# Halves of the matmul array for small matrices in three networks and one attention of an eight-image kernel

## The chip, the cores and the metric

The kernel runs on one core of a Trainium2 chip. The core has a matrix engine (TensorE, PE in the profile; its loads of the stationary matrix are shown apart as PEld), a vector engine (DVE), an activation engine (ACT), a general engine (POOL) and one that issues transfers and clears semaphores (SP). Each works through its own list of instructions in order; between lists there are only semaphores. The metric is the device time of one execution in microseconds (us), lower is better.

## The reference

Eight images and texts (8 x 164 tokens of 64 numbers) go through four pairs of a token mixer and a feed-forward network, each with a residual: `h = h + part(layernorm(h))`. The parts that the change touches, cut to what matters:

```
# second network (ffn1): a shared linear, then four small attentions with queries and keys
sx = einsum('bsh,ndh->bnsd', x, hl_w) + hl_b
q = einsum('bnsd,neod->bneso', sx, wq); k = einsum('bnsd,nod->bnso', sx, wk)
att = softmax(q . k * 4 + causal) ...

# third network (ffn2, second half = ffn2b): 8 experts, top 2, hidden width 170 each
for e in range(8):
    hh = silu(flat @ w1[e].T) * (flat @ w3[e].T)
    out = out + weights[:, e:e+1] * (hh @ w2[e].T)

# third attention (attn3): 8 heads of 64
q = split_heads(x @ Wq + bq); k = split_heads(x @ Wk + bk); v = ...
scores = filter(q . k / 8); attn = softmax(scores); attn = attn * damping(attn); out = ctx @ Wo + bo

# last network (ffn3): 8 experts, top 2, hidden width 128
xn = layernorm(x) * gamma + beta; logits = xn @ Wr + br
h = gelu(xn @ W1[e] + b1[e]); y = y + (h @ W2[e] + b2[e]) * w[e]
```

Everything is in float32, except a few selections in bfloat16.

## The kernel before

The batch is cut into two streams, s0 and s1, of four images each. A stream has two groups of 328 tokens (`GROUPS = 2`, `COLS = 328`), and a group four tiles of 82 tokens (`U = 4`, `TP = 82`). Each stream goes through nine layers: mamba, ffn0, attn1, ffn1, attn2, ffn2a, ffn2b, attn3, ffn3. A layer has a head (norm of `h`, then the tokens are turned: features on partitions, tokens in the columns, in the tile `xT`) and a main part. The main parts of the two streams take turns, s0 then s1, since they share the PSUM banks (`layer.enter` waits for the semaphores `left` of the main before); the head of one stream runs beside the main of the other.

Each layer is written as one generator per engine, and `take_turns` merges the generators of both streams into one list per engine, by a table of numbers, `TURNS`: so many steps of s0, so many of s1, and so on. This table, and the order of the `yield`s, are all that sets the order. Nothing moves at run time.

A matrix of the tokens has 64 features, and its bias stands as a 65th row: the weights lie in the tile `low` with the bias in row 64 and zeros below, and `xT` has a row of ones at row 64 and zeros below. So a multiplication by such weights uses all 128 rows of the array (L2950, L1301, L2127).

What the change touches:

- **ffn1.** L2104 multiplies by `f1_hlT` (64 columns out), ACT copies the result to rows 0 to 63 of `sxT` (L2187), POOL had cleared rows 64 to 127 (L2073, in the first of the two streams only). Then eight steps of one matmul for queries (`f1_qT`) and one for keys (`f1_kT`), L2127; DVE copies the queries out (L2263), ACT the keys (L2198, with a bias read from a tile). Two banks each, so step i waits for the copy of step i - 2. All must be done before the maxima of the scores (L1849, L1851).
- **ffn2b.** 11 chunks of 128 hidden columns (the last has 80) times 2 groups give 22 steps q. Per step: `hidden(q)`, two matmuls on rows 0 to 63 and rows 64 to 127 (L2759); ACT takes the SiLU of the one (L2817); DVE multiplies it by the other (L2836); `gate(q)` spreads the expert's weight (L2770, bfloat16); DVE multiplies by that (L2846, semaphore `gated`, one step late: L2836 of step q stands before L2846 of step q - 1); `down(q)` adds the product to the output (L2778), group 0 to rows 0 to 63 of the bank `S`, group 1 to rows 64 to 127. PE's order is hidden(q+2), down(q), gate(q+2). hidden(q) waits for L2836 of step q - 2, gate(q) for L2846 of step q - 2.
- **attn3.** `queries_keys(i)`, i from 0 to 7: one matmul for queries and one for keys, each with 128 columns of weights and 328 tokens (L2950); DVE copies the queries out (L3201), ACT the keys (L3085). The first four stand ahead of and between the first scores (L3018 to L3025), the others in the steps that follow.
- **ffn3.** `hidden(q)`, 16 matmuls per stream (8 experts, 2 groups), L1301, into four banks in turn; ACT takes the GELU of each (L1349); the router's logits stand in between (L1311). Then the second product with `f3_W2` (L1325, L1327), for which DVE needs the router's weights; their exponential (L1356) stands behind the last GELU on ACT.
- **Heads.** `turn_tokens` (L612) is a transpose of each tile of 82 tokens, four per group, one record of PE each; ACT copies the result to `xT` (L643, in ffn3 L1339 with scale and bias).
- **Start.** DVE clears rows 64 to 127 of `low` (L463) before SP sends the weights.

## Time and profile before

| what | value |
|---|---|
| three timed runs | 1051.4, 1057.68, 1057.72 us, median 1057.68 |
| profiled execution | 1040.05 us, of which the span of the trace 1038.2 us |
| mean granted clock of TensorE | 0.872 of full |
| PE busy | 848.7 us (82%), 6440 matmul records |
| PEld busy | 490.5 us (47%) |
| DVE busy | 761.3 us (73%), 1826 instructions |
| ACT busy | 445.4 us (43%) |
| POOL busy | 156.6 us (15%) |

A float32 matmul leaves two records on PE, a transpose or a bfloat16 matmul one. The end of a record is modelled, and records overlap, so that a busy PE is not a PE at its peak: the distance from one start to the next says what a matmul costs, and the chain of work that ended last says where that matters.

### The profile page before, as it was taken

To read this page: it belongs to the slowest core of one execution; us is meant where nothing else is said; L and a number is where in the kernel's file an instruction comes from. 1 tells how busy PE (TensorE), PEld (TensorE's weight loads), DVE (VectorE), ACT (ScalarE), POOL (GpSimd) and SP (SyncE) were. 2 spreads that over 40 slices of the span, in tenths; PEclk is the share of its full clock that TensorE was granted. 3 is DMA by queue.
4 is the path that set the end of the run, shared out by engine and by line. 5 is a ranking of instruction groups with operands and counts; after the bars stand their busy time and mean duration, and the time that the engine had idled before them with its cause. 6 is when DMAs were issued, how large, how long until landed. Compare 5 with 4: busy or idle time off the path is not lost.

```text
span 1038.2 us, 17726 instructions
## 1 busy us (share of the span) xinstructions
PE 848.7 (82%) x6440; PEld 490.5 (47%) x6440; DVE 761.3 (73%) x1826; ACT 445.4 (43%) x993; POOL 156.6 (15%) x182
## 2 busy tenths in 40 slices
PE   3677678899888989889766799889988768886986
PEld 1233234533565657457426376533345424552465
DVE  7886686687585881496498665776579986998875
ACT  1652763311412106324442512232248881888532
POOL 1353263110000201001332530000000000000000
PEclk7698698699999999899988899999988586756898
DMA  7100000000000000000000000000000000000000
GB/s 213 60 1 1 0 1 0 1 1 1 1 2 1 1 2 3 1 2 2 3 0 2 0 2 2 1 1 1 1 1 1 1 1 1 1 1 1 1 8 7
DMA packets 2999, 8.53 MB, mean 8 GB/s; under 512 B 1593, under 2 KB 1593, under 8 KB 2721
## 3 DMA queue, kind: packets, MB, share of 16 engines
q1 hardware_dynamic: 2914, 7.41, 2.4%
q8 instruction: 51, 0.84, 0.3%
q14 instruction: 34, 0.28, 0.1%
HBM read 7.08 MB, written 0.34 MB: 7 GB/s over the span
## 4 chain that ended last, share of the span: by engine, by line
PE 52%; DVE 27%; ACT 8%; issue 5%; POOL 1%; DVEq 0%; ACTq 0%; POOLq 0%
PE banks L619 3%; PE banks L1687 3%; PE banks L2759 3%; PE banks L1186 3%; PE banks L2778 3%; PE banks L797 2%; DVE ffn_maxima L1911 2%; DVE attn_e L3232 2%; PE banks L1971 2%; DVE attn_low L3214 2%; ACT L3329 2%; DVE attn_peak L3224 2%; PE banks L1301 2%; DVE attn_e L3219 2%; DVE attn_e L3241 2%
## 5 line engine op out<-in xcount | busy, mean ns | idle before, releaser
L599 POOL TENSOR_TENSOR sums<-sums,neg_half 82x4 f32<-82x4 f32 x44 | 45.0, 1033 | 535.2 <-DVE sums L556 535.2
L732 POOL TENSOR_TENSOR mamba_drive<-mamba_spread_b,mamba_dtx 128x328 f32<-128x328 f32 x64 | 56.6, 888 | 58.2 <-ACT mamba_spread_b L890 28.5
L1015 DVE TENSOR_TENSOR_SCAN mamba_state<-banks,mamba_drive 128x328 f32<-128x328 f32 x64 | 53.4, 835 | 12.1 <-issue 6.1
L797 PE MATMUL banks<-mamba_prod,p_embed 128*128 128x328 f32 x128 | 49.5, 472 | 4.1 <-DVE mamba_y L1006 3.6
L1998 ACT ACTIVATE ffn_probs<-banks 82x984 f32<-82x984 f32 x32 | 30.6, 983 | 45.3 <-PE banks L1860 45.0
L619 PE MATMUL banks<-p_embed 128*32 128x256 f32 x168 | 48.4, 414 | 0.8 <-ACT mamba_hid L921 0.5
L3329 ACT ACT_TABLE_LOAD x23 | 29.5, 1283 | 34.6 <-DVEq L367 15.9
L1687 PE MATMUL banks<-low,xT 128*82 128x512 f32 x64 | 35.2, 690 | 11.0 <-issue 9.4
L2817 ACT ACTIVATE ffn2b_act<-banks 128x328 f32<-128x328 f32 (+1 forms) x44 | 19.4, 443 | 54.8 <-PE banks L2759 54.8
L1911 DVE TENSOR_REDUCE ffn_maxima<-banks 82x4 f32<-82x328 f32 x64 | 38.6, 660 | 3.8 <-PE banks L1872 3.3
L890 ACT ACTIVATE mamba_spread_b<-banks 128x328 f32<-128x328 f32 x64 | 28.3, 442 | 29.7 <-PE banks L768 29.7
L3115 ACT ACTIVATE attn_e<-attn_e,attn_peak 128x164 f32<-128x164 f32 x96 | 40.0, 421 | 0.3
L2836 DVE TENSOR_TENSOR ffn2b_hh<-ffn2b_act,banks 128x328 f32<-128x328 f32 (+1 forms) x44 | 21.7, 495 | 25.0 <-PE banks L2759 18.6
L774 PE MATMUL banks<-mamba_bc_parts,p_narrow_scan 96*128 96x328 bf16 x64 | 21.6, 338 | 21.0 <-DVE mamba_prod L1024 17.9
L2759 PE MATMUL banks<-ffn2a_x2T,p_rest 64*128 64x328 f32 (+1 forms) x176 | 36.6, 493 | 1.8 <-DVE ffn2b_hh L2836 1.4
L643 ACT ACTIVATE xT<-banks 64x328 f32<-64x328 f32 x24 | 10.4, 435 | 62.8 <-PE banks L612 62.5
L2979 PE MATMUL banks<-p_embed,attn_e 100*128 100x100 f32 x96 | 20.6, 341 | 19.1 <-DVE attn_e L3232 19.1
L2778 PE MATMUL banks<-ffn2b_hh,p_rest 128*64 128x328 f32 (+1 forms) x88 | 33.5, 471 | 2.8 <-DVE ffn2b_hh L2846 2.7
L2995 PE MATMUL banks<-attn_e,attn_vals 100*64 100x164 f32 x128 | 20.6, 410 | 17.6 <-DVE attn_e L3260 17.3
L898 ACT ACTIVATE banks<-mamba_dt,A 128x326 f32<-128x326 f32 x64 | 34.0, 530 | 1.5 <-DVE mamba_state L1015 1.5
L2093 POOL TENSOR_TENSOR ffn_ov<-ffn_ov,ffn_nonzero 82x128 f32<-82x128 f32 x32 | 14.6, 474 | 125.5 <-DVE ffn_ov L2275 125.4
L1668 POOL TENSOR_TENSOR attn_scale<-attn_scale,neg_half 82x8 f32<-82x8 f32 x16 | 26.5, 1659 | 39.1 <-DVE attn_scale L1783 39.1
(438 smaller groups left out, 2309.2 us busy)
## 6 DMA issues: line engine op xcount, KB each, us to landing
p_rest<-p_rest_dram SPq DMA_DIRECT2D x1, 2476.0 KB
low<-p_low_rest_dram SPq DMA_DIRECT2D x1, 1524.5 KB
patches<-p_patches_dram SPq DMA_DIRECT2D x3, 288.0 KB, 3.5
p_pairs<-p_pairs_dram SPq DMA_DIRECT2D x1, 514.0 KB
...
```

Of the source, the lines that this page charges most:

```text
L599: pool.tensor_tensor(sums, sums, half, ALU.pow).then_inc(rstd_ready, 1)
L619: pe.matmul(bank[96:128, 0:256].rearrange("p (a b) -> p a b", a=2), w.ident[:, 0:32], w.ident[:, :].unsqueeze(1).broadcast_to([128, 2, 128 ...
L732: pool.tensor_tensor(drive[:, q % 3, :], spread_b[:, q % 3, :], dtx[:, g, :], ALU.mult).then_inc(drive_ready, 1)
L797: pe.matmul(S[:, 0:COLS], w.ident[:, :], prod[:, q % 3, :], start=(q % QG == 0), stop=(q % QG == QG - 1)).then_inc(y_sum, 1)
L898: act.activation(decay_bank(q).rearrange("p (b t) -> p b t", b=G)[:, :, 1:], dt[:, g, :].rearrange("p (b t) -> p b t", b=G)[:, :, 1:], ACT ...
L1015: dve.tensor_tensor_scan(state[:, q % 3, :], decay_bank(q), drive[:, q % 3, :], 0.0, ALU.mult, ALU.add).then_inc(scanned, 1)
L1687: pe.matmul(ps[2 * (i % 3) + c][0:TP, :], xT[:, g, u * TP:(u + 1) * TP], wt[:, :, :].rearrange("p h n -> p (h n)"), start=True, stop=True) ...
L1911: last = dve.tensor_reduce(out, both[:, :, :, (0, TP)[t]:(TP, W3)[t]], X, ALU.max)
L2759: last = pe.matmul(ps[2 * (q % 2) + i][0:CHUNKS2[c], 0:COLS], w.f2_w13[half, 128 * c:128 * c + CHUNKS2[c]], x2T[half, g, :], start=True, s ...
L2778: pe.matmul(S[g * D:(g + 1) * D, 0:COLS], w.f2_w2T[0:CHUNKS2[c], c, :], hh[0:CHUNKS2[c], q % 4, :], start=(c == 0), stop=(c == NC - 1)).th ...
L3115: last = act.activation(head, head, ACT.Exp, bias=peak[:, j, m:m + 1], accum_out=total[:, j, m:m + 1])
L3329: act.preload_act_table_set(name)
```

## The change

Four things, and what follows from them.

1. **Row halves.** A matrix of 64 features now uses 64 rows of the array, and two such stand side by side: in ffn1 and attn3 the queries on rows 0 to 63 and the keys on rows 64 to 127 (`f1_qkT`, `a3_Wqk`), in ffn3 the experts in pairs (`f3_W1`). The two matmuls of a pair write different banks. The tokens must lie on both halves for that: `turn_twice` turns each tile twice, with ordinary matmuls, to columns 0 to 63 and 64 to 127.
2. **Column halves.** In ffn1 the product with `f1_hlT` is made twice, to the lower and the upper half of the bank, so that ACT fills all of `sxT`, and POOL's clearing of it is gone. In ffn2b `down` now takes both groups of a chunk together, and waits for both; the order is written anew.
3. **Kept twice.** attn3 still needs `xT` with its row of ones for the values. So ACT writes `xT_twice` (128 rows) and then `xT` (64 rows) for each group.
4. **Biases.** What was the 65th row is now a bias operand of ACT's copy of the keys, of its GELU, and of DVE's copy of the queries; for the router's logits it is one matmul of one row per group.

`TURNS` was changed to fit. The weights moved from `low` to `rest`; `low` is narrower by 3072 columns. The core of the diff, first the new function:

```diff
+def turn_twice(pe, w, bank, src):
+
+    for u in range(U):
+        for half in range(2):
+            last = pe.matmul(bank[half * D:(half + 1) * D, u * TP:(u + 1) * TP], src[:, u, :], w.ident[0:TP, 0:TP],
+                             start=True, stop=True)
+    return last
...
     # ffn3, tensor
-        def hidden(q):
-            g, e = q // 8, q % 8
+        def hidden(c):
+            g, q = c // 4, 2 * c
             pe.wait_ge(xT_ready, g + 1)
             if q >= 4:
-                pe.wait_ge(hid_ready, q - 3)
-            pe.matmul(ps[q % 4][:, 0:COLS], w.f3_W1[:, e, :], xT[:, g, :], start=True, stop=True
-                      ).then_inc(h_ps, 1)
+                pe.wait_ge(hid_ready, q - 2)
+            for half in range(2):
+                rows = slice(half * D, (half + 1) * D)
+                pe.matmul(ps[(q + half) % 4][:, 0:COLS], w.f3_W1[rows, c % 4, :], xT[rows, g, :], start=True, stop=True
+                          ).then_inc(h_ps, 1)
...
+            pe.matmul(ps[4 + g][0:TP, 0:U * 8].rearrange("p (u e) -> p u e", u=U), w.ones_row[:, 0:TP],
+                      w.f3_br[:, :].unsqueeze(1).broadcast_to([1, U, 8]), start=True, stop=False)
...
     # ffn3, scalar
-            act.activation(hid[:, e, g, :], ps[q % 4][:, 0:COLS], ACT.Gelu).then_inc(hid_ready, 1)
+            act.activation(hid[:, e, g, :], ps[q % 4][:, 0:COLS], ACT.Gelu, bias=w.f3_b1[:, e:e + 1]
+                           ).then_inc(hid_ready, 1)
...
     # ffn1
-            pool.memset(sxT[D:128, :, :], 0.0).then_inc(filled, 1)
...
-            pe.matmul(ps[g][0:D, 0:COLS], w.f1_hlT[:, :], xT[:, g, :], start=True, stop=True)
+            for half in range(2):
+                pe.matmul(ps[g][half * D:(half + 1) * D, 0:COLS], w.f1_hlT[:, :], xT[:, g, :], start=True, stop=True)
...
-            for wt, bank, copied, done in ((w.f1_qT, i % 2, q_ready, q_ps), (w.f1_kT, 2 + i % 2, k_ready, k_ps)):
-                if i >= 2:
-                    pe.wait_ge(copied, i - 1)
-                pe.matmul(ps[bank][:, 0:COLS], wt[:, n, :], sxT[:, g, :], start=True, stop=True).then_inc(done, 1)
+            if i >= 2:
+                pe.wait_ge(q_ready, i - 1)
+                pe.wait_ge(k_ready, i - 1)
+            for half, done in enumerate((q_ps, k_ps)):
+                rows = slice(half * D, (half + 1) * D)
+                pe.matmul(ps[2 * half + i % 2][:, 0:COLS], w.f1_qkT[rows, n, :], sxT[rows, g, :],
+                          start=True, stop=True).then_inc(done, 1)
...
     # ffn2b, tensor
-        def down(q):
-            c, g = q // GROUPS, q % GROUPS
-            if q == 0:
+        def down(c):
+            if c == 0:
                 layer.enter(pe)
-            pe.wait_ge(gated, q + 1)
-            pe.matmul(S[g * D:(g + 1) * D, 0:COLS], w.f2_w2T[0:CHUNKS2[c], c, :], hh[0:CHUNKS2[c], q % 4, :],
-                      start=(c == 0), stop=(c == NC - 1)).then_inc(y_ps, 1)
+            pe.wait_ge(gated, GROUPS * (c + 1))
+            for g in range(GROUPS):
+                pe.matmul(S[g * D:(g + 1) * D, 0:COLS], w.f2_w2T[0:CHUNKS2[c], c, :],
+                          hh[0:CHUNKS2[c], (GROUPS * c + g) % 4, :],
+                          start=(c == 0), stop=(c == NC - 1)).then_inc(y_ps, 1)
...
-        for q in range(Q):
-            if q + 2 < Q:
-                hidden(q + 2)
-                yield
-            down(q)
-            yield
-            if q + 2 < Q:
-                gate(q + 2)
-                yield
+        for c in range(NC):
+            for q in range(GROUPS * (c + 1), min(GROUPS * (c + 2), Q)):
+                hidden(q)
+                yield
+                gate(q)
+                yield
+            down(c)
+            yield
...
     # attn3
-            for wt, bank, done in ((w.a3_Wq, q_bank(i), q_ps), (w.a3_Wk, q_bank(i) + 1, k_ps)):
-                pe.matmul(ps[bank][:, 0:COLS], wt[:, 2 * c:2 * c + 2, :].rearrange("p h k -> p (h k)"),
-                          xT[:, g, :], start=True, stop=True).then_inc(done, 1)
+            for half, done in enumerate((q_ps, k_ps)):
+                rows = slice(half * D, (half + 1) * D)
+                pe.matmul(ps[q_bank(i) + half][:, 0:COLS], w.a3_Wqk[rows, c, :], st.xT_twice[rows, g, :],
+                          start=True, stop=True).then_inc(done, 1)
...
+            act.activation(st.xT_twice[:, g, :], st.side[:, 0:COLS], ACT.Copy).then_inc(xT_ready, 1)
+            act.activation(xT[0:D, g, :], st.side[0:D, 0:COLS], ACT.Copy).then_inc(xT_ready, 1)
...
-            act.activation(kf[:, i // 4, i % 4, :], ps[q_bank(i) + 1][:, 0:COLS], ACT.Copy).then_inc(k_ready, 1)
+            act.activation(kf[:, i // 4, i % 4, :], ps[q_bank(i) + 1][:, 0:COLS], ACT.Identity,
+                           bias=w.a3_bk[:, i % 4:i % 4 + 1]).then_inc(k_ready, 1)
...
-            dve.tensor_scalar(qf[:, i // 4, i % 4, :], ps[q_bank(i)][:, 0:COLS], 0.125, None, ALU.mult).then_inc(q_ready, 1)
+            dve.tensor_scalar(qf[:, i // 4, i % 4, :], ps[q_bank(i)][:, 0:COLS], w.a3_bq[:, i % 4:i % 4 + 1], 0.125,
+                              ALU.add, ALU.mult).then_inc(q_ready, 1)
```

What stands in a row on PE in the ffn2b of s1, at the place where the tokens of s0 are turned for attn3 (`ffn2a_x2T` with `p_rest` is `hidden`, `ffn2a_gateT` is `gate`, `ffn2b_hh` is `down`, `p_embed,xn` the turning; the shape is that of the output). Before:

```order
L2759 MATMUL banks<-ffn2a_x2T_268,p_rest 128x328 x2
L612 MATMUL banks<-p_embed,xn 64x82 x4
L2778 MATMUL banks<-ffn2b_hh,p_rest 64x328
L2770 MATMUL banks<-ffn2a_gateT_269,p_narrow_rest 128x328
L2759 MATMUL banks<-ffn2a_x2T_268,p_rest 128x328 x2
L2778 MATMUL banks<-ffn2b_hh,p_rest 64x328
L2770 MATMUL banks<-ffn2a_gateT_269,p_narrow_rest 128x328
```

And now, of the changed kernel (its own line numbers):

```order
L2776 MATMUL banks<-ffn2a_x2T_268,p_rest 128x328 x2
L2787 MATMUL banks<-ffn2a_gateT_269,p_narrow_rest 128x328
L624 MATMUL banks<-p_embed,xn 64x82 x8
L2795 MATMUL banks<-ffn2b_hh,p_rest 64x328 x2
L2776 MATMUL banks<-ffn2a_x2T_268,p_rest 128x328 x2
L2787 MATMUL banks<-ffn2a_gateT_269,p_narrow_rest 128x328
L2776 MATMUL banks<-ffn2a_x2T_268,p_rest 128x328 x2
```

The two `down` of a chunk stand together behind the second gate, and the turning, now eight matmuls, moved from behind a hidden to behind a gate.

The second place is PE at the end of s1's attn3 (`p_rest,attn_kf`), where ffn3 of s0 goes on (`xT` with 128x328 out is `hidden`, 82x8 the logits) and the tokens of s1 are turned for their ffn3. Before:

```order
L3009 MATMUL banks<-p_rest,attn_kf 82x64 x4
L1301 MATMUL banks<-xT,low 128x328
L1311 MATMUL banks<-low,xT 82x8 x8
L1301 MATMUL banks<-xT,low 128x328 x6
L612 MATMUL banks<-p_embed,xn 64x82 x4
L1301 MATMUL banks<-xT,low 128x328 x6
L612 MATMUL banks<-p_embed,xn 64x82 x4
```

And now:

```order
L3032 MATMUL banks<-p_rest,attn_kf 82x64 x4
L1325 MATMUL banks<-p_rest,ones_row 82x32
L1328 MATMUL banks<-low,xT 82x8 x4
L1325 MATMUL banks<-p_rest,ones_row 82x32
L1328 MATMUL banks<-low,xT 82x8 x4
L1316 MATMUL banks<-xT,p_rest 128x328 x6
L624 MATMUL banks<-p_embed,xn 64x82 x8
L1316 MATMUL banks<-xT,p_rest 128x328 x6
L624 MATMUL banks<-p_embed,xn 64x82 x8
```

One of the four early hidden matmuls moved ahead of the end of attn3, each group of logits has a bias matmul before it, and each turning has eight matmuls for four transposes. The order on DVE and ACT is as it was, but for ACT's four added copies to `xT_twice`, each right ahead of its copy to `xT`.

## Rows read from the trace of the kernel before

**Rows 1.** Page, part 4: shares of the chain that ended last, by engine.
```profile
PE 52%; DVE 27%; ACT 8%; issue 5%; POOL 1%; DVEq 0%; ACTq 0%; POOLq 0%
```
**Rows 2.** Stretches: length, busy us (count) per engine, granted clock, DMA share, GB/s.
```profile
50.00:60.00 10.00, 7.47 (x30) 3.45 (x31) 8.85 (x16) 6.83 (x16) 6.99 (x9) 1.00 0.01 2
...
740.00:750.00 10.00, 10.00 (x44) 3.48 (x42) 5.25 (x13) 2.66 (x6) 0.00 (x0) 1.00 0.01 2
...
820.00:830.00 10.00, 6.43 (x28) 3.45 (x30) 9.90 (x23) 7.74 (x22) 0.00 (x0) 0.50 0.00 0
```
**Rows 3.** Timeline, ffn2b of s1: start, length, engine, line, tiles, records [idle before].
```profile
741.27 0.82 PE L2759 MATMUL banks<-ffn2a_x2T,p_rest 64*128 64x328 f32 x4
...
742.03 0.77 PE L2778 MATMUL banks<-ffn2b_hh,p_rest 128*64 128x328 f32 x2
742.14 0.44 ACT L2817 ACTIVATE ffn2b_act<-banks 128x328 f32<-128x328 f32 x1 [1.25 <-PE banks L2759]
742.68 0.49 DVE L2836 TENSOR_TENSOR ffn2b_hh<-ffn2b_act,banks 128x328 f32<-128x328 f32 x1 [0.79 <-PE banks L2759]
...
742.73 0.31 PE L2770 MATMUL banks<-ffn2a_gateT,p_narrow_rest 96*128 96x328 bf16 x1
...
742.97 0.82 PE L2759 MATMUL banks<-ffn2a_x2T,p_rest 64*128 64x328 f32 x4
743.09 0.49 DVE L2846 TENSOR_TENSOR ffn2b_hh<-ffn2b_hh,banks 128x328 f32<-128x328 f32 x1
...
743.72 0.77 PE L2778 MATMUL banks<-ffn2b_hh,p_rest 128*64 128x328 f32 x2
```
**Rows 4.** Timeline, ffn2b of s0, where PE waited for DVE.
```profile
701.29 0.49 DVE L2846 TENSOR_TENSOR ffn2b_hh<-ffn2b_hh,banks 128x328 f32<-128x328 f32 x1
...
701.84 0.77 PE L2778 MATMUL banks<-ffn2b_hh,p_rest 128*64 128x328 f32 x2
```
**Rows 5.** Timeline, end of attn3 of s1: pairs in column halves at full clock.
```profile
976.56 0.50 PE L2995 MATMUL banks<-attn_e,attn_vals 100*64 100x164 f32 x4
976.99 0.50 PE L2999 MATMUL banks<-attn_e,attn_vals_rest 64*64 64x164 f32 x4
```
**Rows 6.** Timeline, ffn1 of s0: queries and keys, and DVE beside them.
```profile
354.96 9.29 PE L2127 MATMUL banks<-ffn_sxT,low 128*128 128x328 f32 x32 [0.23 <-DVE ffn_sx L2252]
...
360.01 0.42 DVE L561 TENSOR_TENSOR xn<-xn,sums 82x256 f32<-82x256 f32 x1 [0.19 <-POOL sums L599]
...
364.92 0.39 PE L1849 MATMUL banks<-ffn_kT,ffn_qT 32*82 32x82 f32 x8 [0.67 <-DVE ffn_qT L2263]
```
**Rows 7.** Timeline, start of attn3 of s0.
```profile
759.76 2.44 PE L2950 MATMUL banks<-xT,low 128*128 128x328 f32 x8 [0.30 <-PE banks L2801]
...
766.80 0.41 DVE L3210 TENSOR_SCALAR attn_low<-attn_mag 128x492 f32<-128x492 f32 x1
```
**Rows 8.** Timeline, start of attn3 of s1.
```profile
870.63 2.53 PE L2950 MATMUL banks<-xT,low 128*128 128x328 f32 x4 [0.30 <-PE banks L3009]
...
878.88 0.40 DVE L3210 TENSOR_SCALAR attn_low<-attn_mag 128x492 f32<-128x492 f32 x1
...
881.78 0.76 PE L612 MATMUL banks<-p_embed,xn 82*64 82x82 f32 x4 [2.70 <-DVE xn L561]
```
**Rows 9.** Timeline, GELUs of ffn3: four in s0 back to back, sixteen in s1.
```profile
980.77 1.45 ACT L1349 ACTIVATE ffn_hid<-banks 128x328 f32<-128x328 f32 x4
...
1009.21 7.93 ACT L1349 ACTIVATE ffn_hid<-banks 128x328 f32<-128x328 f32 x16
```
**Rows 10.** Timeline, two activations of mamba in a row, with a bias from a tile.
```profile
38.34 0.53 ACT L873 ACTIVATE mamba_rest<-banks,p_scan 128x328 f32<-128x328 f32 x1
...
38.76 0.53 ACT L871 ACTIVATE mamba_expo<-banks,p_scan 128x328 f32<-128x328 f32 x1
```
**Rows 11.** The chain in order of time, ffn2b of s1: start, length, what.
```profile
734.92 0.40 PE banks L612 x4
```
**Rows 12.** Timeline, start of the program: DVE behind the last weights' landing.
```profile
17.24 0.22 DVE L482 TENSOR_SCALAR low<-low 65x128 f32<-65x128 f32 x1 [0.32 <-DMA low<-p_low_mamba_dram]
```

84 lines of the change are left out of this document (46 added, 38 removed), and 4 rows, old and new, of the table TURNS.

## The prediction

> **What bounds the kernel now.** I read the chain that ended last first, since PE's 82% busy share alone says little. The chain is PE for 52% and DVE for 27% [rows 1], so a matmul taken away counts only in those stretches where PE carries it. Then I read the timeline of each stretch that the change touches, to see what the next instruction waits for.
>
> Do halves run side by side at all? The kernel has both sorts already. In ffn2b four records of 64 rows, two matmuls in row halves, take 0.75 us from their start to the start of what follows, here gate 742.73, hidden 742.97, down 743.72; the two records of one `down` take 0.70 (742.03 to 742.73) [rows 3]. So the second of a row pair is nearly free. In attn3 four records in column halves at full clock stand 0.43 from the next group [rows 5], where their streams one after another would be longer: a record of 328 columns in a row of eight costs 2.44 / 8 = 0.305 [rows 7], one of 164 about half, four of them 0.61. So column halves overlap too. The change makes pairs of 16 (ffn1) + 22 (ffn2b) + 16 (attn3) + 16 (ffn3) = 70 couples, and takes some 70 x 0.58 = 41 us from PE, with 9.29 / 16 = 0.58 for one matmul [rows 6]. The question is how much of it the chain gives back.
>
> **ffn2b, 76 us for both streams, the largest place.** The period of one step q is 743.72 - 742.03 = 1.69, so 3.38 per chunk [rows 3]. The gaps add up to a loop: hidden starts 741.27, SiLU 742.14 (+0.87), DVE's first product 742.68 (+0.54), DVE's second, of the step before, 743.09 (+0.41), `down` 743.72 (+0.63), gate +0.70, next hidden +0.24: 3.39 for two steps [rows 3]. Where PE really waited, `down` started 0.55 behind the start of DVE's product (701.29 to 701.84) [rows 4], so the 0.63 has 0.08 of slack: PE's own work (0.75 + 0.70 + 0.24 = 1.69) and the loop (3.31) are nearly equal. In the new order PE goes hidden, gate, hidden, gate, down pair. PE's work falls to 2 x 0.75 + 2 x 0.24 + 0.72 = 2.70. But the second gate waits for the product of its chunk's first half, and the down pair and the next hidden stand behind it on PE: hidden 0.87, 0.54, 0.41, 0.55 to the gate, 0.24 to the down pair, 0.70 to 0.75 to the next hidden, 3.31 to 3.36. So the work goes away and the wait for DVE takes its place: 0.05 per chunk, 22 chunks, -1.1 (at best -1.8). The turning of s0's tokens now stands between that gate and the pair, where nothing hides it, and has sixteen records for four. Four cost 0.40 [rows 11]; sixteen in two columns are eight slots, 0.8: +0.4 twice, +0.8. Sum for ffn2b -0.3. Bounds: -15 if only PE's work counted (3.39 - 2.70, 22 times), +13 if column halves ran in turn (0.61 on the loop, 22 times, less the gain).
>
> **ffn1.** In s0 PE runs sixteen matmuls without a break, 9.29, and the scores start at 364.92 [rows 6]. Eight pairs with two banks each make a loop of 0.87 to the copy, 0.53 for ACT's copy with a bias [rows 10] and about 0.05 back, 1.45 for two pairs, 0.73 each: 5.8. But DVE's copies of the queries stand among the norm of s1, of which the last part ends at 360.4, held by POOL [rows 6], with four copies behind it. Those go at 0.41 to 0.73 each: end near 362.9, -2.0. Bounds 0 and -3.5 (9.29 - 5.8). In s1 the same copies stand among the tail of s0 on DVE, which the chain follows there, so I take nothing. The doubled product with `f1_hlT` runs in column halves: +0.1. The clearing by POOL that is gone lies beside DVE's copies, nothing.
>
> **attn3.** s0: the first two steps take 2.44 [rows 7], as pairs 2 x 0.61 to 2 x 0.75, -1.1, and the two that follow give some more; but DVE has the norm of s1 to do before its first `attn_low` at 766.80 [rows 7], a good 6 us of work of its own in the 7. I take -0.7, bounds 0 and -2, less 0.1 for the bias operand of ACT's copy: -0.6. [...] A pair saves 1.2 there and about 0.5 in each of the next two steps; the first `attn_low` at 878.88 [rows 8] comes 1.6 earlier, since POOL's root for the norm stands before it. Against that the turning of ffn3's tokens, on the chain at 881.78 with 0.76 for four records at the low level [rows 8], becomes eight slots of 0.15: +0.5. Sum -1.1, bounds 0 and -2.5. The other eight steps lie beside DVE, which is 99% busy there (9.90 of 10) [rows 2]: nothing. The added copies to `xT_twice` come before anybody waits: nothing, bound +0.5 each, twice.
>
> **ffn3.** Here ACT takes over. Sixteen GELUs take 7.93 in s1, 0.50 apart, held by PE; four that stand ready go (1.45 - 0.44) / 3 = 0.34 apart [rows 9]. With a bias from a tile two activations start 38.76 - 38.34 = 0.42 apart and take 0.53 for 0.44 [rows 10]. With four banks, a pair may start when both GELUs of the pair two before are done: 0.87 + 0.42 + 0.53 + 0.06 = 1.88 for two pairs, 0.94 each, against 1.15 for two matmuls now. Followed through from 1009.21, the last GELU ends at 1016.6 for 1017.1: -0.5 in s1. In s0 the turning of s1's tokens waits for DVE in the middle of the run: -0.4. Bias matmuls of the logits, four, in the shadow of the table load. Bounds for both: +1 and -4.
>
> **Start.** DVE clears less, but stands idle behind a transfer at 17.24 [rows 12]: nothing, bound 1 either way, as the large transfers start earlier.
>
> **Sum.** -0.3 - 2.0 + 0.1 - 0.6 - 1.1 - 0.9 = -4.8 against the profiled execution: 1040.05 to 1035.3. The three timed runs lie 11.4 to 17.7 above it, from something that the trace doesn't show. If it is the lower clock, PE carries more of them and the pairs give more back (0.63 for 0.305 a record). I add 1.5 for that and carry the rest of the distance to the median unchanged: 1057.7 - 6.3 = 1051.4.
>
> [...]
>
> **Rivals.**
> - *PE's saving reaches the end* in ffn2b too. PE's share of the chain speaks for it [rows 1], the 0.08 of slack against it. ffn2b -15 in place of -0.3, the rest at its better bounds: about -25, 1033. All 41 us: 1017. Together 8%.
> - *The timed runs are more bound by PE than the profile*, so that ffn1, attn3 and ffn3 give their better bounds (-3.5, -4.5, -4) and ffn2b -2: -14, 1044. 20%.
> - *Column halves run in turn* in the down pair. Against it: 0.43 for four records [rows 5]. -6 + 13: 1065. 6%.
> - *The clock falls in ffn2b*, the other side. PE's activity there drops from 1.69 per step to 1.35 of 1.66. At the low level a record costs 0.33 more [rows 7, 8], with two slots of hidden, two of down and half of one for the gate on the loop +1.5 a chunk, +32 for all. It decides from about 60% of the stage on, where +19 outweighs the gains and passes 1%. For it: with 6.43 of 10 busy the clock was at 0.50; against: with 7.47 busy in mamba it was 1.00 [rows 2], and ffn2b keeps more. 6%, 1075. [...]
> - *The edits do nothing to the end*, as the norm on DVE and POOL sets each head anyway: 1057, 10%.
>
> The forecast itself, a gain of 2 to 10, has 50%. One per cent, 10.6 us, is about what a measurement of this kernel can tell from no change. Faster by more: the first two rivals and an edge of the forecast, 0.30. Slower by more: the clock and a part of the column halves, 0.10. Within 1%: 0.60. The range 1036 to 1064 leaves out most of the first rival and the clock.
>
> **What would show it.** Right: the two streams of ffn2b still take about 3.3 per chunk with PE idle before the second gate, waiting for DVE; ffn1's scores of s0 start about 8.0 behind its first pair, not 10.0; GELUs about 0.47 apart; PE busy some 35 to 40 us less while the span gives 5. Wrong: a chunk at 2.8, or at 3.9; a granted clock below 1.00 in ffn2b; an order of DVE's waits in attn3 that moves by more than 2.

## The result, and the profile after

The changed kernel takes 1067.42 us (median of 3 runs, 1065.7 to 1072.05), against 1057.68 before: ratio 1.020, 95% interval 1.014 to 1.026. The forecast was 1051.4 with a range of 1036 to 1064. The time lies outside it and on the other side. All ratios here leave disturbed, longer executions out, so a ratio and a pair of medians need not say quite the same; the profiled executions of e4 and e7 below are of that kind, with over 20 us lost before ffn1, and only steps within them are read. The profiled execution of the changed kernel took 1072.05 us with a span of 1069.2, for 1040.05 and 1038.2. These lie 31.0 apart where the ratio is worth some 21, so that part of the shifts below is the luck of these two executions.

The page of the changed kernel, the row of granted clock in 40 slices and the shares of the chain:

```profile
PE 871.9 (82%) x6552; PEld 507.1 (47%) x6552; DVE 760.1 (71%) x1826; ACT 450.7 (42%) x997; POOL 155.7 (15%) x181
...
PEclk8698698699989999999796999999855755567555
...
PE 53%; DVE 17%; issue 15%; ACT 7%; POOL 1%; DVEq 0%; ACTq 0%; POOLq 0%
```

The same row of clock in the page of the kernel before:

```profile
PEclk7698698699999999899988899999988586756898
```

The last nine slices, the rest of attn3 and ffn3, are 755567555 for 586756898. The mean granted clock fell from 0.872 to 0.814. PE, which was to be busy 35 to 40 us less, is busy 23 us more (871.9 for 848.7), since what it saves by pairs (1.37 for 2.44 in attn3 at full clock) it loses by the clock (3.00 for 1.65 a tile in ffn3, below).

To see where the time went I matched DVE's instructions of the two traces one to one. Each figure is how much later the same instruction starts than in the kernel before, in us; the times on the left are those of before.

| at (before) | place | after | ffn2b alone (e1) | ffn3 alone (e3) | ffn1 + ffn2b (e5) | whole rows (e9) | before on 64 rows (e10) |
|---|---|---|---|---|---|---|---|
| 358 | ahead of ffn1 s0 | +2.0 | +9.0 | +3.7 | +1.6 | +7.4 | +7.7 |
| 373 | behind its scores | +0.1 | +9.0 | +3.7 | -0.4 | +5.5 | +7.7 |
| 500 | ffn1 s1, tail | -0.6 | +9.0 | +3.7 | -1.1 | +4.7 | +7.6 |
| 516 | | +3.3 | +9.0 | +3.7 | +2.9 | +8.6 | +7.6 |
| 668 | ffn2a s1 | +4.6 | +8.2 | +3.6 | +4.2 | +9.7 | +6.9 |
| 762 | ffn2b done | -1.3 | +2.6 | +7.4 | -1.5 | +4.3 | +7.9 |
| 777 | attn3 s0, head | -1.3 | +2.6 | +7.4 | -1.5 | +4.6 | +7.6 |
| 792 | | +1.5 | +4.9 | +7.4 | -1.5 | +6.7 | +14.2 |
| 870 | attn3 s1, head | +2.3 | +5.7 | +6.7 | -2.2 | +3.0 | +17.9 |
| 900 | | +5.4 | +5.6 | +7.5 | -1.4 | +2.9 | +25.0 |
| 963 | attn3 s1, tail | +5.4 | +5.5 | +6.7 | -1.4 | +2.5 | +25.0 |
| 979 | ffn3 s0, first product | +9.9 | +8.2 | +11.2 | +0.8 | +6.5 | +33.6 |
| 1009 | its second product done | +24.7 | +8.9 | +12.8 | +1.1 | +10.3 | +54.1 |
| end | | +31.0 | +8.9 | +20.8 | +3.9 | +17.8 | +68.6 |

The column "after" tells the case. Up to 777 the change is 1.3 ahead: -1.9 in ffn1 of s0, +3.9 between 500 and 516, -5.9 between 668 and 762, and +2.6 elsewhere. Then it loses 3.6 in attn3 of s0, 3.1 in that of s1, 19 from there to the end of the second product of s0, and 6.3 in s1. (In attn1, from 280 to 358, which no kernel here changes, some executions lose 7 us or more and others nothing: hence 9.0, 7.4, 7.7 in the first row of the table. The clock there differs from one execution to the next: from 330 to 340 it is 0.50 in e1, e9 and e10, and 1.00 in the kernel before, the changed kernel and e5. Steps within a column are to be read, not its level.)

The execution of before is a lucky one at the end as well. From 963 on the seven kernels that keep ffn3 as it was, without filler there (e1, e2, e5, e11, e12, e13, e14), lose 3.3 to 7.9 against it. Of the 25.6 that the changed kernel loses there, some 18 to 22 are left for its ffn3; e3, with the change of ffn3 alone, loses 14.1.

**ffn3.** The page gives the second product as one group; the timeline shows its token tiles one by one. Changed kernel, PE, first in s0 and then in s1:

```profile
1003.59 2.50 PE L1344 MATMUL banks<-p_rest,ffn_hid 128*82 128x64 f32 x16
...
1006.59 2.50 PE L1344 MATMUL banks<-p_rest,ffn_hid 128*82 128x64 f32 x16
...
1039.95 1.39 PE L1344 MATMUL banks<-p_rest,ffn_hid 128*82 128x64 f32 x16
...
1041.60 1.39 PE L1344 MATMUL banks<-p_rest,ffn_hid 128*82 128x64 f32 x16
1044.12 0.52 PE L1342 MATMUL banks<-bias,ones 3*82 3x512 bf16 x1 [1.14 <-DVE ffn_prod L1125]
1044.57 2.50 PE L1344 MATMUL banks<-p_rest,ffn_hid 128*82 128x64 f32 x16
```

Kernel before, the same tiles of s0:

```profile
992.36 1.39 PE L1327 MATMUL banks<-p_rest,ffn_hid 128*82 128x64 f32 x16
994.12 0.38 PE L1325 MATMUL banks<-bias,ones 3*82 3x512 bf16 x1 [0.37 <-DVE ffn_prod L1112]
994.42 1.39 PE L1327 MATMUL banks<-p_rest,ffn_hid 128*82 128x64 f32 x16
...
996.07 1.39 PE L1327 MATMUL banks<-p_rest,ffn_hid 128*82 128x64 f32 x16
```

The change doesn't touch these matmuls. Where nothing is waited for, a tile starts 3.00 behind the last (1006.59 - 1003.59) for 1.65 before (996.07 - 994.42). It takes 2.50 in 14 of 16 tiles; before it is 1.39 in all 16. The granted clock is 0.50 from 1005 to 1025 there, for 1.00 from 990 to 1005 before.

**attn3.** Stretches of 10 us (length, busy us and count by engine, granted clock), the changed kernel:

```profile
740.00:750.00 10.00, 8.38 (x44) 3.04 (x44) 5.41 (x12) 2.66 (x6) 0.00 (x0) 1.00 0.00 0
776.00:786.00 10.00, 10.00 (x53) 5.93 (x50) 7.92 (x17) 6.76 (x24) 0.00 (x0) 0.50 0.00 0
888.00:898.00 10.00, 10.00 (x51) 5.59 (x50) 9.06 (x20) 7.27 (x25) 0.00 (x0) 0.50 0.00 0
```

and the kernel before:

```profile
776.00:786.00 10.00, 10.00 (x79) 6.90 (x78) 9.93 (x23) 8.96 (x29) 0.00 (x0) 1.00 0.01 2
888.00:898.00 10.00, 10.00 (x74) 6.73 (x72) 9.93 (x23) 8.49 (x28) 0.00 (x0) 0.97 0.01 2
```

PE is busy 10.00 of 10 in all four. Before, the clock rises there to 1.00, PE gets through 79 records and DVE is the bound (9.93). After, it stays at 0.50, PE gets through 53, and DVE waits. A share of busy time doesn't tell these apart; the clock and the count do. In the changed kernel the clock is at 0.50 from 768 to 833 without a break; before it is 1.00 from 776 to 790.

**ffn1**, answering to [rows 6], PE of the changed kernel:

```profile
356.97 1.37 PE L2143 MATMUL banks<-ffn_sxT,p_rest 64*128 64x328 f32 x8 [0.46 <-DVE ffn_sx L2269]
359.37 1.38 PE L2143 MATMUL banks<-ffn_sxT,p_rest 64*128 64x328 f32 x8 [1.03 <-DVE ffn_qT L2280]
...
364.99 0.39 PE L1867 MATMUL banks<-ffn_kT,ffn_qT 32*82 32x82 f32 x8 [0.71 <-DVE ffn_qT L2280]
```

8.02 from the first pair to the scores, for 9.96.

**ffn2b**, answering to [rows 3, 4], one chunk of s1 in the changed kernel:

```profile
743.07 0.82 PE L2776 MATMUL banks<-ffn2a_x2T,p_rest 64*128 64x328 f32 x4
...
743.83 0.31 PE L2787 MATMUL banks<-ffn2a_gateT,p_narrow_rest 96*128 96x328 bf16 x1
743.94 0.44 ACT L2834 ACTIVATE ffn2b_act<-banks 128x328 f32<-128x328 f32 x1 [1.86 <-PE banks L2776]
...
744.07 0.82 PE L2776 MATMUL banks<-ffn2a_x2T,p_rest 64*128 64x328 f32 x4
744.47 0.50 DVE L2853 TENSOR_TENSOR ffn2b_hh<-ffn2b_act,banks 128x328 f32<-128x328 f32 x1 [1.40 <-ACT ffn2b_act L2834]
744.88 0.49 DVE L2863 TENSOR_TENSOR ffn2b_hh<-ffn2b_hh,banks 128x328 f32<-128x328 f32 x1
...
745.43 0.31 PE L2787 MATMUL banks<-ffn2a_gateT,p_narrow_rest 96*128 96x328 bf16 x1 [0.54 <-DVE ffn2b_hh L2863]
...
745.67 0.77 PE L2795 MATMUL banks<-ffn2b_hh,p_rest 128*64 128x328 f32 x4
...
746.38 0.82 PE L2776 MATMUL banks<-ffn2a_x2T,p_rest 64*128 64x328 f32 x4
```

The chunk takes 3.31, and the second gate waits 0.54 for DVE.

### The profile page after: what moved, and what is told of

The parts are those of the page before. It is cut to its first block, busy times and chain, and to the rows that moved or that the text cites. A ratio compares the mean times of both kernels' runs of the same rounds, so it can differ in the third digit from the quotient of the medians.

```text
span 1069.2 us, 17952 instructions
## 1 busy us (share of the span) xinstructions
PE 871.9 (82%) x6552; PEld 507.1 (47%) x6552; DVE 760.1 (71%) x1826; ACT 450.7 (42%) x997; POOL 155.7 (15%) x181
## 4 chain that ended last, share of the span: by engine, by line
PE 53%; DVE 17%; issue 15%; ACT 7%; POOL 1%; DVEq 0%; ACTq 0%; POOLq 0%
PE banks L1705 3%; PE banks L632 3%; PE banks L1344 3%; PE banks L2776 3%; PE banks L1199 3%; PE banks L810 2%; DVE ffn_maxima L1929 2%; PE banks L1989 2%; PE banks L1863 1%; PE banks L1547 1%; PE banks L2795 1%; PE banks L1878 1%; PE banks L1998 1%; PE banks L787 1%; PE banks L2787 1%
## 5 line engine op out<-in xcount | busy, mean ns | idle before, releaser
L1125 DVE TENSOR_TENSOR ffn_prod<-banks,ffn_hot 82x512 f32<-82x512 f32 x32 | 21.9, 686 | 24.0 <-PE banks L1344 19.2
L1344 PEld LDWEIGHTS banks<-p_rest,ffn_hid 128*82 128x82 f32 x256 | 34.9, 246 | 6.5 <-issue 6.5
L1344 PE MATMUL banks<-p_rest,ffn_hid 128*82 128x64 f32 x256 | 37.8, 337 | 0.0
L2853 DVE TENSOR_TENSOR ffn2b_hh<-ffn2b_act,banks 128x328 f32<-128x328 f32 (+1 forms) x44 | 21.7, 495 | 21.2 <-ACT ffn2b_act L2834 17.8
```

Source lines behind the costliest of these rows:

```text
L1344: last = pe.matmul(o[0:TP, e * D:(e + 1) * D], hid[:, e, g, u * TP:(u + 1) * TP], w.f3_W2[:, e, :], start=False, stop=(e == 7))
```

## Experiments: which part of the change costs

The parts can be built one by one. Each kernel below is the kernel before plus the named parts.

> The kernel before with the new order of ffn2b alone (column halves in down, with its own numbers of turns). In the changed kernel's trace the stretch from the start of ffn2b to its end, both streams, was 5.9 us shorter than before. Theory 1 (the gain of ffn2b is real, and the loss of the whole comes from a lower clock in ffn3): about 1052, a gain of 4 to 7, granted clock in ffn3 as before. Theory 2 (the stages pass their gains on as losses wherever they stand, the clock falls later for any edit): 1057 or more.

Measured: 1050.11 us, ratio 1.005 (1.001 to 1.008), so theory 1's gain of 4 to 7 did not come, nor a loss like that of the whole change. ffn2b gives 5.6 between 668 and 762, as in the whole change, but the run gives 3.1 back in attn3 s0 between 777 and 807, whose code is that of before: 2.62 at 777, 5.69 at 807. ffn2b's part is no large loss, and its gain is not kept.

> The changed kernel with ffn3 as it was: hidden matmuls one by one on all 128 rows with the bias as a row, transposes in its head, no bias matmul for the logits. ffn1, ffn2b and attn3 keep their changes. To make room, one small tile lies in space that is unused at its time. [...] Theory 2 (the loss comes from attn3's lower clock, which ffn3 only inherits): the second product still at 3.01, time about 1067.

Measured: 1058.49 us, ratio 1.011 (1.005 to 1.016). The second product of ffn3 is at 1.39 in all 16 tiles. The two attn3 stages lose 3.6 (777 to 870) and 2.5 (870 to 900), for 3.6 and 3.1 in the changed kernel. Against the changed kernel this is worth 0.009 of the time, some 9 us. My first theory, that ffn3's pairs by themselves leave the clock low for the second product, gave 15 to 20 for that, an estimate.

> The kernel before with the change of ffn3 alone. Theory 1: second product at 3.01 per tile of tokens in most of both streams, 10 to 20 slower than before, about 1070. Theory 2 (inherited from attn3): second product at 1.65, 1057 or a little less.

Measured: 1065.27 us, ratio 1.020 (1.015 to 1.026), though the profile shows s0's tiles all at 1.39 and only five of s1 at 2.50, one at 1.94. ffn3's part by itself costs as much as the whole change, in time; the parts do not add up, since e2 without it costs 0.011. Together with e2: the loss sits in ffn3 and attn3.

## Experiments: filler

`spare` is the kernel's own filler, matmuls of 256 columns on all 128 rows whose result nobody reads. e4 is the changed kernel with one of them, of 32 columns of weights, behind each of the 16 tiles of ffn3's second product; it only adds work.

> [...] Theory 1 (the clock): the filler brings the granted clock up in ffn3, a tile takes about 2.1 for 3.01, and the kernel is 5 to 15 faster than the changed one. Theory 2 (work and waits of ffn3 itself): 7 to 14 slower.

```
             last.then_inc(y_ps, 1)
+            spare(pe, w, st.side, 1)
             yield
```

Measured: ratio 1.011 (1.004 to 1.018), for 1.020 (1.014 to 1.026) without it. The intervals overlap; the profiles bear the difference out, with 16.1 lost from 963 to the end for 25.6. Work was added and the time went down. The tiles of s0 show the moment at which the clock comes back (0.50 from 1024 to 1031, 0.98 from 1034 to 1041):

```profile
1026.78 2.50 PE L1344 MATMUL banks<-p_rest,ffn_hid 128*82 128x64 f32 x16
1030.77 2.50 PE L1344 MATMUL banks<-p_rest,ffn_hid 128*82 128x64 f32 x16
1034.53 1.39 PE L1344 MATMUL banks<-p_rest,ffn_hid 128*82 128x64 f32 x16
1036.73 1.39 PE L1344 MATMUL banks<-p_rest,ffn_hid 128*82 128x64 f32 x16
```

With the filler a tile takes 2.20 at full clock, so it costs 0.55 where 1.65 was possible, and saves 0.8 against 3.00. From its start to that of the next matmul the filler takes 0.54 at full clock (1035.85 to 1036.39) and 0.99 at 0.50 (1029.21 to 1030.20), which is 9 to 16 for 16 tiles; the 2.1 a tile and the 7 to 14 of theory 2 rest on a lower estimate of mine that no run shows.

> The changed kernel with two filler matmuls (256 columns, result unused) behind each of the pairs 2 to 7 of ffn3's first product. Nothing is left out. Theory (TensorE idles between the pairs, and the clock falls before the second product): the filler takes the idle place, GELU still sets the step at 0.42 us, the second product of both streams starts at full clock and stays there: 16 of 16 tiles at 1.39 with a period of 1.65, about 12 us shorter in the window of the second product of s0 than the changed kernel, ratio to before 1.005 to 1.01. Rival (the clock falls within the second product itself, by its own waits on VectorE): the tiles stay at 2.50 in the main, and the filler brings under 3 us.

```
         for c in range(2, 4 * GROUPS):
             hidden(c)
+            spare(pe, w, st.side, 2)
             yield
```

Measured: 1063.19 us, ratio 1.015 (1.009 to 1.022). All 16 tiles run at 1.39, 1.65 apart but for one, as the theory had it. The total is worse than the 1.005 to 1.01 of the forecast: the second product of s1 starts 21.1 behind the start of the last tile of s0, for 15.3 in the changed kernel, so the filler doesn't fit wholly beside GELU, and attn3's two losses (2.8 between 777 and 792, 3.1 between 870 and 900) are still there.

> The kernel before with the same one filler matmul behind each token tile of ffn3's second product that the changed kernel was given. Nothing is left out. Theory (filler helps only by keeping the clock up, and before has it at 1.00 there already): no gain, 0.998 to 1.003, second product at 1.39 us in all 16 tiles, period 1.65. Rival (filler helps by something else, or costs its 0.1 to 0.2 us in each of 32 tiles): the ratio is off by the same -0.009 as in the changed kernel, or +0.003 to +0.006.

The diff is that of e4, on the kernel before. Measured: 1056.56 us, ratio 1.006 (1.001 to 1.011), all 16 tiles at 1.39 but 2.20 apart. The rival's +0.003 to +0.006 is what came, at its edge: where the clock is up already, filler is only a cost. So what it gave in e4 came by the clock.

## Experiments: overlap or rows

What lowers the clock? My first theory was that pairs side by side leave PE idle for longer.

> The changed kernel with ffn3's experts in another order: in each half of 4 matmuls the weights and tokens lie on one half of the rows, so neighbours can no longer run side by side; the instructions, their sizes, their waits and the half rows are as in the changed kernel, and nothing is left out of the computation. Theory (side-by-side pairs leave TensorE idle for longer between the steps that GELU sets, and the granted clock falls to 0.50 there): here the clock stays at 1.00 more often, and more than the 2 of 16 token tiles of the second product of s0 run at 1.39; the period of a tile is 1.65 against 3.01 us where it does; ratio to the kernel before about 1.01, some 9 us under the changed kernel. Rival (half the rows at work, not the overlap, or the wait of 1.14 us before s1's product is what lowers the clock): 12 or more of the 16 tiles stay at 2.50, and the time is that of the changed kernel, ratio 1.02.

```
-            for half in range(2):
-                rows = slice(half * D, (half + 1) * D)
-                pe.matmul(ps[(q + half) % 4][:, 0:COLS], w.f3_W1[rows, c % 4, :], xT[rows, g, :], start=True, stop=True
+            for j in (q % 8, q % 8 + 1):
+                rows = slice(j // 4 * D, (j // 4 + 1) * D)
+                pe.matmul(ps[j % 4][:, 0:COLS], w.f3_W1[rows, j % 4, :], xT[rows, g, :], start=True, stop=True
                           ).then_inc(h_ps, 1)
```

Measured: 1083.89 us, ratio 1.035 (1.027 to 1.044), and all 16 tiles at 2.50. The theory fell, and further than the rival had it: PE is busy for longer with the same work (884.6 for 871.9) and the mean clock is lower still (0.808 for 0.814). Overlap is worth something (0.015 of the time, with the changed kernel's 1.020 beside it), and so the next suspect is the matmuls themselves. Those use 64 rows. The kernel before used all 128, 65 with weights and bias and zeros below, and the trace writes such a matmul as 128*128 [rows 7].

> The changed kernel with one thing altered in two places: the first product of ffn3 and the queries and keys of attn3 use all 128 rows of the weights and of the twice-kept tokens instead of rows 0:64 and 64:128 in turn. Each result is then the sum of two experts' (of query and key) products, so the output is not the reference's; count, columns, waits and order of the instructions are those of the changed kernel. Theory (matmuls on half the rows are what keeps the granted clock low: e6, without side-by-side pairs but on half rows, was slower still, and filler on whole rows restored the clock): in attn3 of both streams the clock reaches 1.00 in the stretch around 775 to 785 and 888 to 898 as in the kernel before, the two losses of 2.8 and 2.7 us are gone, 16 of 16 tiles of ffn3's second product run at 1.39 us, and the ratio to the kernel before is 0.995 to 1.002. Rival (half rows have nothing to do with it; what counts is the new order of the waits, the biases in ScalarE or the doubled turning): clock at 0.50 in the same places, at most 4 of 16 tiles at 1.39, ratio 1.015 to 1.035.

```
-                pe.matmul(ps[(q + half) % 4][:, 0:COLS], w.f3_W1[rows, c % 4, :], xT[rows, g, :], start=True, stop=True
+                pe.matmul(ps[(q + half) % 4][:, 0:COLS], w.f3_W1[:, c % 4, :], xT[:, g, :], start=True, stop=True
...
-                pe.matmul(ps[q_bank(i) + half][:, 0:COLS], w.a3_Wqk[rows, c, :], st.xT_twice[rows, g, :],
+                pe.matmul(ps[q_bank(i) + half][:, 0:COLS], w.a3_Wqk[:, c, :], st.xT_twice[:, g, :],
```

> The kernel before with only the 65th row (the biases) left out of the first product of ffn3 and of the queries and keys of attn3, so that these matmuls use rows 0:64; the output lacks these biases. Nothing else changes, no pair lies side by side. Theory (half rows lower the clock): the second product of ffn3 falls to 2.50 us a tile in most of the 16 tiles (14 to 16 in the changed kernel and e6), attn3 stays at 0.50 around 776 to 786, and the ratio is 1.02 to 1.035. Rival (something else of the change lowers the clock): all 16 tiles at 1.39, clock 1.00 around 776 to 786, ratio 0.998 to 1.002.

```
-            pe.matmul(ps[q % 4][:, 0:COLS], w.f3_W1[:, e, :], xT[:, g, :], start=True, stop=True
+            pe.matmul(ps[q % 4][:, 0:COLS], w.f3_W1[0:D, e, :], xT[0:D, g, :], start=True, stop=True
...
-                pe.matmul(ps[bank][:, 0:COLS], wt[:, 2 * c:2 * c + 2, :].rearrange("p h k -> p (h k)"),
-                          xT[:, g, :], start=True, stop=True).then_inc(done, 1)
+                pe.matmul(ps[bank][:, 0:COLS], wt[0:D, 2 * c:2 * c + 2, :].rearrange("p h k -> p (h k)"),
+                          xT[0:D, g, :], start=True, stop=True).then_inc(done, 1)
```

Measured, one against the other on one chip: whole rows put into the changed kernel, 1.003 (0.998 to 1.008), just above the forecast; 64 rows for 128 in those matmuls of the kernel before, with the same count of instructions, the same columns and the same order, 1102.6 us, 1.050 (1.043 to 1.056), more than forecast. The rows that e10 leaves out are the one with the bias and 63 of zeros. By themselves they cost nothing: at full clock the first eight records of attn3 s0 take 2.44 with 64 rows as with 128. The stretches around the head of attn3 s0, e10:

```profile
782.00:792.00 10.00, 10.00 (x42) 5.82 (x40) 8.11 (x17) 5.08 (x17) 0.00 (x0) 0.50 0.00 0
786.00:796.00 10.00, 10.00 (x37) 5.52 (x35) 5.93 (x14) 5.03 (x17) 0.00 (x0) 0.50 0.00 0
```

the same eight records, then in ffn3 a stretch that holds the whole second product of s0, one of its tiles, the hidden matmuls of s1 and the last tile, e10:

```profile
767.69 2.44 PE L2950 MATMUL banks<-xT,low 64*128 64x328 f32 x8 [0.30 <-PE banks L2801]
1031.00:1055.00 24.00, 24.00 (x138) 19.57 (x136) 11.67 (x22) 2.15 (x4) 0.00 (x0) 0.50 0.02 5
1052.73 2.50 PE L1327 MATMUL banks<-p_rest,ffn_hid 128*82 128x64 f32 x16
1062.16 13.48 PE L1301 MATMUL banks<-xT,low 64*128 64x328 f32 x24
1097.19 2.50 PE L1327 MATMUL banks<-p_rest,ffn_hid 128*82 128x64 f32 x16
```

the same hidden matmuls in the kernel before:

```profile
1009.79 6.86 PE L1301 MATMUL banks<-xT,low 128*128 128x328 f32 x24 [2.36 <-ACT ffn_hid L1349]
```

and e9, then its tiles of ffn3's second product, in s0 and s1:

```profile
786.00:796.00 10.00, 8.76 (x71) 6.07 (x69) 9.71 (x22) 9.15 (x29) 0.00 (x0) 0.97 0.00 0
```

```profile
1001.30 1.39 PE L1344 MATMUL banks<-p_rest,ffn_hid 128*82 128x64 f32 x16
...
1029.33 1.39 PE L1344 MATMUL banks<-p_rest,ffn_hid 128*82 128x64 f32 x16
1031.77 2.08 PE L1344 MATMUL banks<-p_rest,ffn_hid 128*82 128x64 f32 x16
1034.36 2.50 PE L1344 MATMUL banks<-p_rest,ffn_hid 128*82 128x64 f32 x16
```

In e10 the clock is 0.50 in both stretches and all the 16 tiles are at 2.50. The sixteen profiles agree on attn3 of s0. In all of them the clock falls near the start of the stage. In the ten whose queries and keys use 128 rows (before, e1, e3, e5, e8, e9, e11 to e14) it is back at 1.00 after 3 to 11 us, for 10 to 14 us. In the six with 64 rows (changed, e2, e4, e6, e7, e10) it stays at 0.50 for 65 us or more. A rival would be that the clock falls by each change between whole and half rows. The scores that stand beside the queries and keys use 64 rows in both kernels, so e10 has fewer such changes there, not more; and the 24 records of its hidden matmuls in s1 stand in a row without any, at 0.56 each (13.48 / 24), for 0.29 before (6.86 / 24), which is about the ratio of the two clock levels (0.50 from 1062 to 1076 in e10, 1.00 from 1009 to 1017 before). Both speak against this rival.

Rows are not all of it, though. The second product has 128 rows in every kernel, and in e10 it runs for 24 us without a pause at 0.50, where before it ran at 1.00. In s0 it keeps the level that it finds in either kernel (all eight tiles at 1.39 before, at 2.50 in the changed kernel), while in e4 the same tiles with filler between them came up after two. What in these matmuls makes the difference is not shown here.

In e9 all eight tiles of s0 are at 1.39, and the 3.1 us of attn3 s1 are no longer lost (2.98 at 870, 2.88 at 900). Two things are not as the theory had them. e9 still loses 2.1 at 777 to 792, for 2.8. And in s1 the clock still falls within the second product, after two tiles, as in e3 and the changed kernel: 10 tiles at full clock for the 16 forecast. There PE waits for DVE's product between the second tile and the third (0.66 before, 0.75 in e9, 1.14 in the changed kernel), with whole rows or half. So the half rows explain the low clock in attn3 and in s0 of ffn3, and not all of ffn3's s1; what holds s1 up in the kernel before I have not tried. In s0 of ffn3 it takes the half rows of both stages, by these profiles: with those of ffn3 alone (e3) or of attn3 alone (e2) its tiles are at 1.39. And the profiles of e3 and e9 are nearly alike from 963 to the end (14.1 and 15.3 lost), while the timed runs are at 1.020 and 1.003: that whole rows repair the changed kernel is told by the timed runs, whose intervals lie apart, and not by these two profiles.

## Experiments: what is worth keeping

> The kernel before with two edits: the halves in ffn1 and in ffn2b; attn3 and ffn3 as before. Nothing is left out of the computation. Theory (the edits save what their waits allow, and lower granted clock further on takes it back): ffn1 s0 gives -1.9 and ffn2b -5.6 to -5.9 at their places, as in the kernels measured so far; attn3 starts some 3 us late again, and attn3 s0, whose own code is that of before, does not lose the 3.6 us that it lost in the kernel without ffn3's edit; the second product of ffn3 runs at 1.39 us for 8 records in all 16 tiles. Against the kernel before 0.995 to 1.005. Rival (the +3.6 and +2.7 us in the two attn3 stages of that kernel come from ffn1's and ffn2b's edits through the clock, not from attn3's own): the same losses appear here, ratio 1.005 to 1.01.

Measured: 1044.79 us, ratio 0.996 (0.993 to 1.000). attn3 s0 loses nothing at 777 to 792 and all 16 tiles are at 1.39. The two kernels differ by attn3's part alone, and stand at 0.996 and 1.011, so the rival, which put e2's losses on ffn1 and ffn2b, falls in the main. In attn3 s1 no kernel with whole rows loses more than 0.9 between 870 and 900, and none with half rows less than 2.5. In attn3 s0 it is less clean: four kernels with whole rows there (e1, e12, e13, e14) lose 2.3 at 777 to 792 too, and 3.1 up to 870; in them the clock is up for 10 us and not 14. So of the changed kernel's 3.6 up to 870 only 0.5 is surely that of the half rows.

> The same kernel as e5 (halves in ffn1 and ffn2b alone), timed in more rounds, to learn whether it beats the kernel before. Theory: its two places give -1.9 and -3 to -5.6 us and no half-row stage stands before a stretch that TensorE bounds at full clock, so the ratio is 0.993 to 0.998 with an upper end below 1. Rival (e5's 0.9964 was the chance of the clock in untouched stages): 0.999 to 1.004.

Measured: 1045.46 us, 0.995 (0.9914 to 0.9985), the interval below 1. This version beats the kernel before by half a per cent.

Even so ffn1's part loses 3.9 us between 500 and 516, in code that the change leaves alone: so do the changed kernel, e2, e6, e7 and e9 (e4 loses 1.3), and none without that part does (e1, e3, e8, e10, e13). The start of the stretch, by windows, in e11 and in e14 below:

```profile
500.00:506.00 6.00, 5.07 (x51) 2.92 (x48) 1.74 (x6) 1.24 (x4) 4.40 (x6) 0.72 0.01 3
```

```profile
500.00:506.00 6.00, 4.46 (x58) 2.88 (x56) 2.34 (x8) 1.99 (x5) 4.91 (x7) 1.00 0.01 3
```

Three kernels were to price it.

> Halves in ffn1 and ffn2b as in e5 and e11, with 5 instead of 2 filler matmuls (256 columns each, result unused) in ffn1 behind the two-stream softmax, where TensorE waits for GpSimd anyway (around 503 us). Every kernel with ffn1's halves loses 3.9 us between 500 and 516 at a granted clock of 0.50 where the kernel before has 1.00; none without them does. Theory (the clock falls there for lack of work, and filler holds it as it did in ffn3): clock 1.00 through 503 to 516, the 3.9 us are not lost, and the time is some 3 us under that of e11 (ratio 0.990 to 0.995). Rival (the clock falls by what ran earlier, and filler comes too late or fills the path itself): the shift between 500 and 516 stays at +3.5 or more, ratio 0.995 to 1.0.

```
         layer.leave(pe, "tensor", sm.o_turned, sm.halves)
-        spare(pe, w, S, 2)
+        spare(pe, w, S, 5)
```

Measured: ratio 0.994 (0.988 to 0.999). The loss at that place shrinks from 3.9 to 2.5 (-2.25 at 500, +0.26 at 516). Neither the full return of the theory nor the full loss of the rival; against e11 the difference is within the intervals.

> The kernel of e1 (halves in ffn2b alone) beside e12 on one chip, to price ffn1's halves. Theory (ffn1's halves give -1.9 and lose 3.9 at 500 to 516, and the rest is chance): this kernel is 1 to 3 us faster than one with ffn1's halves, ratio to before 0.992 to 0.996, and its shift between 500 and 516 is under 0.2 us. Rival (e1's 1.0046 holds: without ffn1's halves the attn1 stage runs on a lower clock): ratio 1.002 to 1.008.

Measured: 1054.98 us, 0.999 (0.993 to 1.005), no loss at 500 to 516. So ffn1's part is not worth leaving out: its interval overlaps those of e11 and e12, and its middle is above theirs. The theory's 0.992 to 0.996 did not come.

> Halves in ffn1 and ffn2b as in e5, but ffn1's queries and keys use all 128 rows of weights and tokens; each is then the sum of the query and key products, so the output is not the reference's. Theory (the 3.9 us between 500 and 516 come from a shift of the other work against the clock, since ffn1's halves lie at 352 to 361 and 430 to 440, long before): the loss stays, +3 or more, while the gain of 1.9 us at 358 to 373 shrinks or goes. Rival (half rows at 430 to 440 are what lowers the clock later, as in ffn3 and attn3): the shift between 500 and 516 is under 1 us.

Measured: 1051.13 us, 0.996 (0.989 to 1.002). The shift between 500 and 516 is 0.00, the rival's outcome; but the 1.9 us of ffn1 s0 are gone as well (-2.89 at 358 and at 373), so the work meets the clock at the same moments as before. Rows and timing are not told apart here, and this stays open.

## Why the prediction was wrong, step by step

**The failing step: ffn3 at "-0.9", and attn3 at "-0.6" and "-1.1".** These were counted as so many instructions at the clock of the rows before. The prediction knew that the clock could fall and priced it for ffn2b alone, at 6%. In ffn2b the clock stood at 1.00 (740 to 750 above) but for 3.4 us from 693 on. It fell in attn3 and ffn3, where matmuls on 128 rows became matmuls on 64 (0.50 for 1.00 from 776 to 786, and in ffn3's second product of s0): +3.6 for -0.6 and +3.1 for -1.1 in attn3, and +25.6 from 963 to the end for -0.9 in ffn3. Up to 3.1 of the 3.6 and 3 to 8 of the 25.6 may be the luck of the execution of before, since kernels with these stages unchanged lose as much. No term and no rival held the rest. Of the signs that the prediction named for being wrong, two came: a clock below 1.00 in ffn2b, which cost little, and a move of more than 2 in attn3.

**Busy time and the clock.** The prediction looked for the low clock where PE would be busy less, by the two stretches with 6.43 of 10 busy at 0.50 and 7.47 at 1.00 [rows 2]; that the one sets the other was my estimate. In e10 PE was busy 10.00 of 10 at 0.50, and in the kernel before 10.00 of 10 at 1.00; e6, where PE is busy 884.6 us for 871.9, was slower (1.035 for 1.020). Busy time as the page of the profile counts it does not tell the two levels apart; putting the matmuls of two stages on half the rows brought the lower one, by e10.

**ffn1, "-2.0".** Right in size and in mechanism: -1.9 at 358 to 373 in each kernel that has it (-1.6 in e4). That nothing happens in s1 was wrong if the loss at 500 to 516 is ffn1's: every kernel with its pairs on half rows has one there, of 1.3 to 3.9.

**ffn2b, "-0.3".** The loop was right: 3.31 a chunk (forecast 3.31 to 3.36), the second gate 0.54 behind DVE's product, the down pair's records in column halves side by side (four in 0.71, 745.67 to 746.38), and the turning in 0.72 (forecast 0.8). The size of the sum was off. Between 668 and 762 the shift is -5.9, of which 2.6 come before 684, where ffn2a still runs and the kernel with nothing but filler in ffn3 (e8) has 2.8 as well: the clock there dips to 0.62 in the profile of before (676 to 680). From 684 to 762 there are -3.3 for -0.3. The loop explains 22 x 0.08 = 1.8 of it, less than 0.6 for the turning; the remaining 2 lie where ffn2a of the other stream is threaded through and at the change of stream, and I have not taken them apart.

**attn3.** The pairs do what was said: eight records of the first two steps take 1.37 for 2.44 [rows 7], and the four of s1 1.47 for 2.53 [rows 8]. That is 1.8 and 1.7 times as fast; it is so for these matmuls and not for the kernel. A pair takes 0.69 there (1.37 / 2), with nothing but pairs in a row, for two slots of 0.305, and 0.75 in ffn2b, between matmuls of other forms [rows 3, 7]. So of the 0.14 by which ffn2b's 0.75 lies above two slots, 0.08 stands in attn3 too, without another form beside it, and no run takes the other 0.06 apart. In s1 the four records of before took 0.63 each for 0.305 in s0 [rows 7, 8], and the granted clock from 870 to 874 was 0.50 in both traces. The 1.2 that a pair was to save there, a part of the -1.1, is two of these records; measured, 1.06 (2.53 - 1.47). PE's head start of s1 comes to nothing, since the turning of the next stage and the rest of attn3 run on the low clock (0.52 from 883 to 900, for 0.97 from 888 to 898 before). Changed kernel, PE in s0 and in s1:

```profile
758.96 1.37 PE L2973 MATMUL banks<-xT_twice,p_rest 64*128 64x328 f32 x8 [0.30 <-PE banks L2818]
...
872.92 1.47 PE L2973 MATMUL banks<-xT_twice,p_rest 64*128 64x328 f32 x4 [0.30 <-PE banks L3032]
...
883.86 1.36 PE L624 MATMUL banks<-p_embed,xn 82*64 82x82 f32 x16 [2.65 <-DVE xn L565]
```

The doubled turning, 1.36 for 0.76 [rows 8], is about the +0.5 that was forecast.

**GELU in ffn3.** Activations that stand ready go 0.42 apart, as forecast from mamba's rows [rows 10], (1.80 - 0.53) / 3. But sixteen of s1 take 8.92 for 7.93 [rows 9], not 7.4, since they wait for pairs at half clock (0.50 from 1031 to 1036). Changed kernel, ACT:

```profile
1031.72 1.80 ACT L1366 ACTIVATE ffn_hid<-banks,p_rest 128x328 f32<-128x328 f32 x4
1034.28 2.05 ACT L1366 ACTIVATE ffn_hid<-banks,p_rest 128x328 f32<-128x328 f32 x4 [0.76 <-PE banks L1316]
1036.85 3.79 ACT L1366 ACTIVATE ffn_hid<-banks,p_rest 128x328 f32<-128x328 f32 x8 [0.52 <-PE banks L1316]
```

**The rivals.** "PE's saving reaches the end", "more PE bound" and "column halves in turn" did not come. "The clock falls in ffn2b" named the right thing in the wrong stage. The 1.5 added for the timed runs, by which pairs give more back at a low clock, overlooked that the half rows themselves can lower the clock (0.50 for 1.00 in attn3, e10). As for the start, "nothing" holds within the spread that untouched stages show (+1.6 at 95 us).
